# The order of PE's work in step 5 and steps 29 to 31 of a two-layer graph network

**Profiler page.** How to read it: one execution, slowest core, us unless ns; L and a number is a source line. 1 busy time by engine, 2 the same in 40 slices (tenths; PEclk the granted TensorE clock), 3 DMA queues, 4 the chain that set the end, 5 groups by cost and what they waited for, 6 DMA issues and landing times.

```text
span 332.5 us, 10622 instructions; the slowest of 8 cores (331.5 to 332.5 us)
## 1 busy us (share of the span) xinstructions
PE 324.6 (98%) x4239; PEld 299.7 (90%) x4239; DVE 259.9 (78%) x718; ACT 226.4 (68%) x591; POOL 198.7 (60%) x229
## 2 busy tenths in 40 slices
PE   8999999999999999999999999999999999999996
PEld 7899999899989999888898899889998999899885
DVE  4797868688779976999589986999688876668662
ACT  3679777777887667757776677775786567775340
POOL 2274856665578736586647855588466674664340
PEclk9999999999999999999999999999999999999999
DMA  7968400000002186646855468745653551000103
GB/s 189 273 186 204 168 2 2 2 3 4 2 0 35 37 172 207 159 132 165 241 160 145 128 124 239 196 131 142 172 196 71 171 152 57 2 0 3 65 2 125
DMA packets 26073, 37.13 MB, mean 112 GB/s; under 512 B 2332, under 2 KB 17704, under 8 KB 26024
## 3 DMA queue, kind: packets, MB, share of 16 engines
q1 hardware_dynamic: 25864, 35.93, 38.5%
q0 software_dynamic: 160, 0.52, 1.3%
HBM read 21.24 MB, written 15.20 MB: 110 GB/s over the span
## 4 chain that ended last, share of the span: by engine, by line
PE 75%; DVE 13%; ACT 3%; POOL 3%; DMA 2%; issue 2%; SPq 2%; DVEq 0%; POOLq 0%; ACTq 0%
PE dense L1089 34%; PE dense L1033 21%; PE probT L1196 8%; PE score L1175 5%; DMA stage<-L_gnn_Wk 2%; DVE logit L876 2%; DVE v L734 2%; POOL prob L498 2%; PE dense L1346 2%; DVE hT_lo L789 1%; PE probT L1157 1%; PE score L1346 1%; DVE qk L777 1%; DVE pT_lo L734 1%; PE dense L1363 1%
## 5 line engine op out<-in xcount | busy, mean ns | idle before, releaser
L498 POOL TENSOR_TENSOR prob<-prob,rtotal 128x512 f32<-128x512 f32 x64 | 71.5, 1132 | 50.5 <-DVE rtotal L808 50.5
L669 ACT ACTIVATE prob<-logit,low 128x256 f32<-128x256 f32 x128 | 63.9, 502 | 18.3 <-DVE low L876 17.5
L1033 PE MATMUL dense<-hT_hi,wq_hi 64*128 64x256 f32 x208 | 58.7, 282 | 1.5 <-POOL wk_lo L441 0.8
L1033 PE MATMUL dense<-hT_hi,wk_hi 64*128 64x256 f32 x208 | 58.6, 282 | 0.0
L1033 PE MATMUL dense<-hT_lo,wk_hi 64*128 64x256 f32 x208 | 57.7, 278 | 0.0
L1033 PE MATMUL dense<-hT_hi,wq_lo 64*128 64x256 f32 x208 | 57.7, 278 | 0.0
L1033 PE MATMUL dense<-hT_hi,wk_lo 64*128 64x256 f32 x208 | 57.7, 277 | 0.0
L1033 PE MATMUL dense<-hT_lo,wq_hi 64*128 64x256 f32 x208 | 57.7, 277 | 0.0
L876 DVE CUSTOM_DVE_ANT_0 logit<-score,mask 128x256 f32<-128x256 f32 x128 | 47.4, 417 | 6.4 <-PE score L1175 6.2
L604 ACT ACTIVATE orest<-probT 64x256 f32<-64x256 f32 x64 | 24.4, 381 | 29.6 <-PE probT L1196 28.8
L457 POOL TENSOR_TENSOR oT_lo<-omain,oT_hi 128x256 fp32r<-128x256 f32 x32 | 23.8, 743 | 34.7 <-ACT oT_hi L608 34.6
(11 more groups left out here) (205 smaller groups left out, 1129.6 us busy)
## 6 DMA issues: line engine op xcount, KB each, us to landing
prob_aside<-stage SPq DMA_DIRECT2D x68, 128.0 KB, 2.8
stage<-prob_aside SPq DMA_DIRECT2D x17, 512.0 KB, 4.0
xr<-x SPq DMA_DIRECT2D x7, 512.0 KB, 5.5
out<-xr SPq DMA_DIRECT2D x7, 512.0 KB, 5.8
h_aside<-h_blocks SPq DMA_DIRECT2D x16, 128.0 KB, 2.9
h<-h_aside SPq DMA_DIRECT2D x4, 512.0 KB, 5.3
stage<-L_gnn_Wq SPq DMA_DIRECT2D x4, 256.0 KB, 6.0
stage<-L_gnn_Wk SPq DMA_DIRECT2D x4, 256.0 KB, 6.5
```

The source lines that it names most:

```text
L498: pool.tensor_tensor(prob[:, e, :, :, :], prob[:, e, :, :, :], rtotal[:, e * NT:(e + 1) * NT].unsqueeze(1).unsqueeze(3).to_broadcast((P, N ...
L669: act.activation(prob[:, e, :, t, :], logit[:, e, t, :].rearrange("p (m n) -> p m n", m=NT), ACT.Exp, bias=low[:, k:k + 1], scale=-1.0, ac ...
L1033: mm = pe.matmul(accs[part][:, 0:N], (wq, wk)[part][s][own, k, cols(c)], hT_of(n // PAIRS)[m][own, k, :], start=(phase == 0 and k == 0 and ...
```

**Timings so far.**

- median of 3 runs: 335.3 us (334.3 to 335.33)
- the profiled execution, its own time: 334.3 us
- its span, slowest core: 332.5 us (cores 331.5 to 332.5)
- PE busy: 324.6 us, 98%
- DVE busy: 259.9 us, 78%
- ACT busy: 226.4 us, 68%
- POOL busy: 198.7 us, 60%
- granted clock of TensorE: 0.999 to 1.000 of full speed
- chain that ended last: PE 75%, DVE 13%, ACT 3%, POOL 3%

**Reference program.**

```python
def _L0(x, adj, Wq, bq, Wk, bk, Wv, bv, Wo, bo):      # h: (64, 256, 512), 8 heads of 64
    q = (x @ Wq + bq).reshape(b, n, H, HD)
    k = (x @ Wk + bk).reshape(b, n, H, HD)
    v = (x @ Wv + bv).reshape(b, n, H, HD)
    scores = jnp.einsum('bqhd,bkhd->bhqk', q, k) / jnp.sqrt(jnp.float32(HD))
    scores = scores + (1.0 - adj)[None, None, :, :] * -1000000000.0
    attn = jax.nn.softmax(scores, axis=-1)
    out = jnp.einsum('bhqk,bkhd->bqhd', attn, v).reshape(b, n, d)
    return out @ Wo + bo

def _L1(x, adj, weight, bias):
    y = jnp.einsum('nm,bmd->bnd', adj, x)
    return jnp.einsum('bnd,do->bno', y, weight) + bias

h = jnp.maximum(_layernorm(x), 0.0)
x = x + _L0(h, adj, ...)
h = jnp.maximum(_layernorm(x), 0.0)
x = x + _L1(h, adj, ...)
```

**Modification.** In step 5 the turn of h of batch 2 goes from between the attention's second phase and the rest of Q, K to ahead of the attention; ACT and DVE drain it ahead of the attention's output, and ACT's wait for Q, K of step 7 becomes one for those of step 3 (the h of batch 1 lies in another buffer). In step 29 the turn of P goes behind the first phase of W_o's first half, the second phase of Q, K comes before the attention, and the second phase of W_o is cut in two around the attention's first phase. In step 30 the turn of P goes from the step's head to behind the scores and y's first phase; in step 31 behind the scores. On ACT and DVE V of batch 7 (and every finished product) is drained before the output of step 27's attention in step 29; the output of step 28's attention comes after Q, K of step 31; in steps 29 and 30 DVE makes all four logits ahead of the low part of the turned P.

```diff
+        def turns_h_first(g):
+            i, c = divmod(g, PAIRS)
+            return c == 1 and i == 1
...
                 if kind == "ht" and 2 <= n < FIRST_BY_BLOCKS:
-                    act.wait_ge(filled["qk"], count_of(n * PAIRS - 1, 1))
+                    act.wait_ge(filled["qk"], count_of((n if hT_of(n - 1) is hT else n - 1) * PAIRS - 1, 1))
...
@@ ACT's loop
+                if g >= 1 and finished_in(g - 1):
+                    hi_of_both(*finished_in(g - 1))
                 if attended_late(g - 2):
                     orest_of(g - 2)
-                if g >= 1 and finished_in(g - 1):
-                    hi_of_both(*finished_in(g - 1))
...
-                elif not short(g - 1):
+                elif not short(g - 1) and g != LAST_BY_DMA + 2:
+                    if turns_h_first(g):
+                        hi_of_both("ht", i + 1)
                     for k in attended_in(g):
                         orest_of(k)
-                if c == 1 and i + 1 < NB and not short(g):
+                if c == 1 and i + 1 < NB and not short(g) and not turns_h_first(g):
                     hi_of_both("ht", i + 1)
...
+                if g == LAST_BY_DMA + 2:
+                    orest_of(g - 1)
...
@@ DVE's loop
+                if 1 <= g < LAST and finished_in(g - 1):
+                    drain_both(*finished_in(g - 1))
                 if attended_late(g - 2):
                     omain_of(g - 2)
-                if 1 <= g < LAST and finished_in(g - 1):
-                    drain_both(*finished_in(g - 1))
...
                 logits(g, 0)
+                if LAST_BY_DMA + 2 <= g < LAST:
+                    logits(g, 1)
                 if g >= 1 and not by_dma(g - 1):
                     pT_lo(g - 1, 0)
                     pT_lo(g - 1, 1)
-                logits(g, 1)
+                if not LAST_BY_DMA + 2 <= g < LAST:
+                    logits(g, 1)
...
+                if turns_h_first(g):
+                    drain_both("ht", i + 1)
-                if not short(g) and not short(g - 1):
+                if not short(g) and not short(g - 1) and g != LAST_BY_DMA + 2:
                     for k in attended_in(g):
                         omain_of(k)
-                if c == 1 and i + 1 < NB and not short(g):
+                if c == 1 and i + 1 < NB and not short(g) and not turns_h_first(g):
                     drain_both("ht", i + 1)
...
+                if g == LAST_BY_DMA + 2:
+                    omain_of(g - 1)
...
@@ PE
-                                elif closes and (phase == 0 or chunks in (FRONT, BACK[0:1])):
+                                elif closes and (phase == 0 or chunks in (FRONT, BACK[0:1]) or (kind, n, chunks) == ("wo", NB - 2, FRONT[1:])):
                                     through(mm, kind)
...
                 if behind:
+                    kind, n, chunks = product_of(g)
+                    rows_phase(kind, n, 0, chunks)
                     turn(g - 1)
+                    qk_phase(g + 2, 1, ALL_K)
+                    rows_phase(kind, n, 1, chunks[:1])
+                    attend_phase(g - 1, 0)
+                    rows_phase(kind, n, 1, chunks[1:], swapped=False)
+                    attend_phase(g - 1, 1)
+                    continue
...
+                if turns_h_first(g):
+                    turn_h(i + 1)
                 for k in attended_in(g):
                     attend_phase(k, 0)
...
-                if c == 1 and i + 1 < FIRST_BY_BLOCKS:
+                if c == 1 and i + 1 < FIRST_BY_BLOCKS and not turns_h_first(g):
                     turn_h(i + 1)
...
             g = LAST - 1
-            turn(g - 1)
             scores(g)
             rows_phase("y", n - 2, 0, range(NT))
+            turn(g - 1)
             rows_phase("wo", n - 1, 0, BACK)
+            rows_phase("y", n - 2, 1, range(0, 1))
             attend_phase(g - 1, 0)
-            rows_phase("y", n - 2, 1, range(0, 1))
+            rows_phase("y", n - 2, 1, range(1, NT), swapped=False)
             attend_phase(g - 1, 1)
-            rows_phase("y", n - 2, 1, range(1, NT), swapped=False)
             rows_phase("wo", n - 1, 1, BACK)
             g = LAST
+            scores(g)
             turn(g - 1)
-            scores(g)
             rows_phase("w1", n - 2, 0, ALL_K)
```

**After the run.** New time over old: 0.9959, so close to no change.

The kernel after takes 333.36 us (median of 5 runs, 333.22 to 333.7), the kernel before in the same comparison 334.97 us (334.3 to 335.33). The ratio of the mean times is 0.9959, with a 95% interval of 0.9942 to 0.9977: 1.4 us faster, between 0.8 and 1.9 (the medians differ by 1.6 us).

What follows compares the result with a forecast made beforehand. The prediction took PE, 98% busy at full clock, to bound the kernel. Its terms summed to 0.4 + 1.0 - 0.1 = 1.3 us, from 335.3 to 334.0 us, range 332.9 to 335.3.

Steps and rivals of the forecast that it cites:

- PE bounds the kernel, and only its gaps count: Whole kernel: PE is 98% busy at full clock with unchanged work, so only gaps in its queue count.
- Step 29: W_o's wait for V's drain, the attention's wait for P's low part and slow restarts all go: 1.0 us gained.
- Step 5: Turn of h some 1.3 us earlier clears the drain before step 6's scores; less 0.15 us own wait, 0.4 us gained.
- Steps 30 and 31 add nothing: Almost no gap there before; the new order only keeps waits away and adds nothing to the sum.
- 0.1 us given back in the last steps: Last steps, where the chain runs through DVE's logits, drains and normalisation rather than PE: 0.1 us taken off.
- The slower end: Step 28's late output holds step 30's turn of P, Q, K drains hold y, logits hold h: 336.0 us; slower 0.06.

**Why the prediction was right, and where it was off.**

The kernel after took 333.36 us against a forecast of 334.0 us, and the gain was 1.4 us by the ratio of the means (0.8 to 1.9) against 1.3 us. The main cause is step 29: the first product of W_o no longer waits for V, the attention hardly waits for the low part of P, and the step fell from 8.90 to 8.04 us on the median core. The price of that is 0.34 us in steps 30 and 31, which leaves 0.52 us. Steps 5 and 6 gave 0.47 us together. That makes 1.0 us; the remaining 0.4 us of the measured gain was in no stage that the change touches, and the 1.0 us lies within the interval.

- *PE bounds the kernel, and only its gaps count.* Right. PE's busy time stayed at 325 us (98%) while the span fell by 1.1 us, so the gain could only be read from distances between starts.
- *Step 29: V drained first, W_o ahead of the turn and Q, K behind it remove all waits, 1.0 us.* Right in mechanism, 0.86 us in size. The first pair behind the turn is still slow, and the attention still starts 0.13 us later than an undisturbed pair would, which I had counted as gone: the low part of P ends 2.64 us after the start of the turn, and the work put between is shorter. The parts don't add up one by one. With only the drain order of V and output swapped, step 29 took 9.33 us, because the late output then idled the turn of P by 0.31 us and the attention idled 0.69 us. With everything but that swap, V drained last, it took 9.10 us, because W_o idled 0.76 us for V. Only together did they give 8.04 us.
- *Step 5: the turn of h, 1.3 us earlier, gets the drain out of the way; its own wait costs 0.15 us; 0.4 us gained.* This step failed, and that its size was near (0.47 us) is luck. The drain was late because ACT waited 0.89 us for Q, K of step 7, a guard on a buffer that the h of batch 1 doesn't use. With that wait shortened alone, and the turn left where it was, the scores of step 5 came 16.27 us ahead of those of step 7 instead of 17.01: 0.74 us gained. Of this 0.49 us came in step 5, the amount that I had read for it, and 0.25 us in step 6, which I had left out: there DVE's low part of P had come late for the attention. The earlier turn gives nothing and costs 0.27 us, not 0.15, as putting it back into the kernel after showed (16.54 to 16.27 us). With the turn early and the old wait, the same distance was 18.34 us. I had read the change of the wait as a detail of the move and priced the move.
- *Steps 30 and 31 add nothing.* Wrong: they take 0.34 us longer. The attention of step 30 comes right behind the low part of P, as its turn now stands closer ahead, and W_1 of step 31 idles 0.32 us for the low part of y, which DVE makes behind the output of the attention that the new order puts later.
- *0.1 us given back in the last steps, through logits, drains and normalisation.* Not seen where I had put it: behind the last W_o product the kernel took 18.98 us against 19.00.
- *The slower end: the late output holds the turn of step 30.* It is a true mechanism, kept away by the new order of steps 30 and 31. With step 29 changed and everything else left as it was, the turn of P idled 1.56 us for the output and the kernel was 0.2% slower than before (ratio 1.0023, 1.0004 to 1.0043).

So the near hit of the sum rests on misses that cancel: 0.14 us too much for step 29 and 0.24 us too little taken off behind it, against 0.07 us too little for steps 5 and 6 and some 0.4 us outside the change. That 0.4 us stays open; in the two profiles the scores of step 5 start 0.29 us earlier after than before, behind unchanged code.

**What to carry to other kernels.**

When an engine waits for a drain, follow the drain back to its own idle time before moving work: here a one-line guard on a buffer was worth 0.74 us, and the move made beside it cost 0.27 us. An order change across engines is priced as a whole: step 29 won 0.86 us with the drain order and the rest of its change together, and either alone lost (0.43 and 0.20 us). And when a gain is under 0.5% of the time, cut the span at landmarks of the bounding engine on every core; the stages agreed to a few hundredths of a microsecond where the kernel times spread over one.

**What the runs showed of the hardware.**

PE pays for a hand-over even where no idle time is noted. After the transposes of a turn the first pair of a 64x512 product was 0.31 us from the next instead of 0.23 us (289.86 to 290.17 us after). Behind the low part of P the first pair of a 64x256 attention was 0.19 to 0.22 us from the next instead of 0.12 us (285.56 to 285.75 us; 292.09 to 292.31 us). What in PE causes this was not tried.

The idle time noted beside a wait is less than what the wait costs, as it is counted from the modelled end of the matmul ahead. Before the change, W_o in step 29 has 0.26 us noted, but starts 0.94 us after the turn instead of 0.46, which is 0.48 us lost; its first pair is slower by another 0.11 us. The attention behind it has 0.32 us noted, but starts 0.71 us after the pair ahead instead of 0.23, again 0.48 us, and 0.07 us more in its first pair. Price such a wait by the distance between starts.
